# A two-block transformer kernel: expert tiles reordered by token half, the convolution begun among them, the first half's tail placed beside the inverse transform, the lag net without divisions between layers, keys before queries

**Profile.** The page is one execution under the profiler, slowest core; times in us unless marked ns, Lnnn a source line. Parts: engine busy times, 40 slices in busy tenths (PEclk is TensorE's granted clock), DMA queues, the critical chain, the costliest instruction groups (busy, mean ns, idle before and its releaser), DMA issues.

```text
span 364.6 us, 4490 instructions
## 1 busy us (share of the span) xinstructions
PE 314.7 (86%) x1632; PEld 177.5 (49%) x1644; DVE 235.8 (65%) x403; ACT 141.4 (39%) x235; POOL 108.6 (30%) x144
## 2 busy tenths in 40 slices
PE   1329878979989999989999999999989999899864
PEld 0105655633333444646864455556545556466732
DVE  1577798999989631365695455554757767753583
ACT  2013534541667677421455355553361110012240
POOL 5750100571661223100002212222002877900141
PEclk9999999999999999969699999999999999999998
DMA  7939500185000000000000000000000000000001
GB/s 254 317 91 426 233 0 0 23 138 102 1 3 2 3 3 0 2 0 2 0 1 2 0 0 3 0 0 2 1 2 0 0 2 0 0 0 0 3 0 58
DMA packets 6269, 15.23 MB, mean 42 GB/s; under 512 B 1384, under 2 KB 3816, under 8 KB 5608
## 3 DMA queue, kind: packets, MB, share of 16 engines
q1 hardware_dynamic: 5685, 14.41, 13.0%
q0 software_dynamic: 512, 0.53, 0.6%
q10 hardware_dynamic: 51, 0.01, 0.0%
HBM read 12.01 MB, written 0.52 MB: 34 GB/s over the span
## 4 chain that ended last, share of the span: by engine, by line
PE 66%; DVE 15%; POOL 7%; ACT 4%; DMA 4%; issue 3%; SPq 0%; DVEq 0%; POOLq 0%; ACTq 0%
PE ps L302 64%; DMA xc<-emb,idx_s 2%; DVE rw L1504 2%; POOL xc L393 2%; DMA arena<-arena 1%; PE ps L544 1%; DVE arena L1484 1%; POOL arena L518 1%; PE ps L959 1%; DVE xc L1308 1%; DVE st L1307 1%; DVE xc L1704 1%; POOL share L518 1%; DVE share L1474 1%; POOL share L519 1%
## 5 line engine op out<-in xcount | busy, mean ns | idle before, releaser
L1504 DVE TENSOR_REDUCE rw<-ps 128x1 f32<-128x512 f32 (+2 forms) x80 | 45.6, 627 | 5.9 <-PE ps L302 5.5
L1168 ACT ACTIVATE arena<-ps 128x1024 f32<-128x1024 f32 (+3 forms) x48 | 37.6, 812 | 28.7 <-PE ps L302 28.2
L302 PE MATMUL ps<-arena 96*128 96x512 bf16 (+7 forms) x192 | 42.9, 328 | 3.0 <-DVE rw L1504 1.9
L302 PE MATMUL ps<-bfc_s 128*128 128x512 bf16 (+2 forms) x168 | 42.9, 359 | 0.4 <-issue 0.2
L302 PE MATMUL ps<-xs,e_hi 128*128 128x512 f32 x96 | 41.3, 430 | 0.0
L1573 DVE TENSOR_TENSOR arena<-ps,arena 128x512 f32<-128x512 f32 x48 | 33.0, 691 | 11.6 <-ACT arena L1194 11.3
L302 PE MATMUL ps<-xs,e_lo 128*128 128x512 f32 x96 | 39.4, 410 | 0.0
L1194 ACT ACTIVATE arena<-ps 128x512 f32<-128x512 f32 x48 | 28.7, 598 | 26.5 <-PE ps L302 22.9
L302 PE MATMUL ps<-share,tu_s 128*128 128x384 f32 x96 | 32.5, 488 | 0.0
L302 PEld LDWEIGHTS ps<-arena 96*128 96x128 bf16 (+1 forms) x192 | 15.8, 98 | 30.4 <-DVE rw L1504 14.8
L302 PE MATMUL ps<-share,rp 128*128 128x256 f32 x14 | 8.5, 712 | 21.9 <-DVE share L1339 12.5
(11 more groups left out here) (256 smaller groups left out, 490.1 us busy)
## 6 DMA issues: line engine op xcount, KB each, us to landing
arena<-arena SPq DMA_DIRECT2D x24, 96.0 KB, 2.8
w<-wpack SPq DMA_DIRECT2D x1, 2089.0 KB, 10.5
arena<-tm SPq DMA_DIRECT2D x2, 1024.0 KB, 5.8
arena<-epack SPq DMA_DIRECT2D x1, 1540.0 KB, 11.1
arena<-rope SPq DMA_DIRECT2D x1, 1024.0 KB, 13.4
tu_s<-tu SPq DMA_DIRECT2D x2, 512.0 KB, 12.0
tk_s<-tk SPq DMA_DIRECT2D x2, 512.0 KB, 13.5
rp<-rpack SPq DMA_DIRECT2D x1, 678.5 KB, 4.0
```

What stands on the lines that cost most here:

```text
L302: return nc.tensor.matmul(o, l, r, start=start, stop=stop, **kw)
L1168: nc.scalar.activation(pt[:, n % PT_SLOTS, :, lo:512], ps[:, bank:bank + 2, lo:512], ACT.Exp, scale=HD ** -0.5).then_inc(S("exp_done"), 1)
L1504: V.tensor_reduce(top_view(m, part)[:, at:at + len(heads), i], src, AXX, ALU.max, negate=True).then_inc(S("ring_read"), 1)
```

**Old kernel.**

| | before |
|---|---|
| median of 3 runs | 364.33 us (363.55 to 367.49) |
| time of the profiled execution | 366.29 us |
| span of the profile | 364.6 us |
| mean granted TensorE clock | 0.976 |
| PE busy | 314.7 us (86%), 1632 instructions |
| DVE busy | 235.8 us (65%), 403 |
| ACT busy | 141.4 us (39%), 235 |
| POOL busy | 108.6 us (30%), 144 |
| chain that ended last | PE 66%, DVE 15%, POOL 7%, ACT 4%, DMA 4%, issue 3% |

**Computes.**

```python
h = W[x] + pe                                        # 2 x 1024 x 64
h = h + linear_attention(layernorm(h))               # 8 heads; elu(q)+1, elu(k)+1, context = k^T v
h = h + block(layernorm(h))                          # causal softmax attention, then 8 experts, top 2
h = h + gated_convolution(layernorm(h))
h = h + layernorm(h) @ weight.T + bias

# experts, on 2048 tokens (all eight computed, weighted, summed)
for e in range(8):
    out = out + weights[:, e:e+1] * ((silu(flat @ w1[e].T) * (flat @ w3[e].T)) @ w2[e].T)   # hidden 170

# gated convolution, D1 = 192
u = silu(x @ u_w.T + u_b);  v = silu(x @ v_w.T + v_b)
a = rpe(idx)     # lag net: 3 layers  h = relu(h / (rms(h) + 1e-8)) @ lw[i].T + lb[i], then an output layer
out = irfft(rfft(a, 2n) * rfft(v, 2n))[:n]
out = (u * out) @ o_w.T + o_b
r = (x - out) @ t_w.T + t_b
x + silu(r / (rms(r) + 1e-8))
```

**Change tried.** The lag net keeps its layer values undivided: each layer multiplies its bias with the running root (`scale_r`) instead, and one reciprocal is left, after the last layer; the whole net now stands ahead of the embedding in VectorE's order, and the zeroing of `geo` with it. The keys are projected ahead of values and queries, the queries in two halves, and the addition of `bproj` to `h` moves from VectorE to GpSimd. The expert steps go through both sequences' first halves before the second halves; the first half's expert sum, third norm, transposes, four v tiles and folds are put among the expert steps 9 to 15. The first two spectra and one u tile stand between the last expert sum and the second half's transposes; the first stream's spectra of all four frequency tiles come ahead of the others. Output and residual projection of the first half are put beside the inverse's units 2 and 3, and its norms beside the second half's. Several runs of `keep_warm` (matmuls whose result is not used) are removed or resized. The weight columns of `kv1` are laid out to match.

```diff
+SPECS = [(kt, 0) for kt in range(NK)] + [(kt, x) for kt in range(NK) for x in (1, 2)]
+SPEC_BANKS = (0, 2, 0, 2, 4, 0, 2, 4, 0, 2, 4, 0)
+UV = ([("v", t) for t in V_TILES[0:4]] + [("u", 0)] + [("v", t) for t in V_TILES[4:8]] +
+      [("u", t) for t in range(1, NT)])
+UV_BANKS = (5, 5, 5, 5, 6, 4, 6, 4, 6) + (6,) * 7
+EARLY_V = ((13, 0), (13, 1), (13, 2), (14, 0))
+O3_BANKS = ((6, 6), (7, 6))
...
     nc.gpsimd.memset(va1[:, :, P:P + 1], 1.0).then_inc(S("constants"), 1)
-    pool.wait_ge(S("qmin"), 1)
+    pool.wait_ge(S("n1"), 2)
+    pool.wait_ge(ld_w, 16)
+    nc.gpsimd.tensor_tensor(h[:].rearrange("p j b c -> p j (b c)"), h[:].rearrange("p j b c -> p j (b c)"),
+                            spread(W("bproj"), 1, NT), ALU.add).then_inc(S("constants"), 1)
...
-        pool.wait_ge(S("t3_mean"), a + 1)
-        nc.gpsimd.tensor_tensor(st[:, 3, 8 * a:8 * a + 8], st[:, 1, 8 * a:8 * a + 8], halves[:], ALU.pow).then_inc(S("t3_root"), 1)
+    pool.wait_ge(S("t3_mean"), 1)
+    nc.gpsimd.tensor_tensor(st[:, 3, 0:8], st[:, 1, 0:8], halves[:], ALU.pow).then_inc(S("t3_root"), 1)
...
-        if i == LAYERS - 1:
-            pe.wait_ge(ld_bf, 16)
-            keep_warm(2, 7)
...
-    transposes(sq, 2, S("n1"), S("T1"))
-    pe.wait_ge(ld_w, 16)
-    for c in range(2):
-        pe.wait_ge(S(("xT1_lo", "xT1_hi")[c]), 1)
-        mm(ps[:, 4 + c], W("q1"), xT[:, c * 512:(c + 1) * 512]).then_inc(S("q1"), 1)
-    KVB = (0, 1, 2, 3)
-    for j in range(NT):
-        mm(ps[:, KVB[j // 2], (j % 2) * 256:(j % 2 + 1) * 256], xT[:, j * P:(j + 1) * P], W("kv1")).then_inc(S("kv1"), 1)
-    keep_warm(6, 6)
     pe.wait_ge(S("r_act"), LAYERS + 1)
     nc.tensor.transpose(ps[:, 7, 0:P], rh[:, 3, 0:P], idt[:])
     nc.tensor.transpose(ps[:, 7, P:2 * P], rh[:, 3, P:2 * P], idt[:]).then_inc(S("r_T"), 1)
+    pe.wait_ge(ld_bf, 16)
+    pe.wait_ge(S("first_centred"), 1)
+    keep_warm(14, 6)
...
+    for x in range(2):
+        for j in range(NT):
+            if x == 0 and j % 4 == 0:
+                pe.wait_ge(S(("xT1_lo", "xT1_hi")[j // 4]), 1)
+            ins = mm(ps[:, 2 * x + j // 4, (j % 4) * P:(j % 4 + 1) * P], xT[:, j * P:(j + 1) * P],
+                     W("kv1", x * P, (x + 1) * P))
+            if j % 4 == 3:
+                ins.then_inc(S("kv1"), 1)
+    for c in range(2):
+        mm(ps[:, 4 + c], W("q1"), xT[:, c * 512:(c + 1) * 512]).then_inc(S("q1"), 1)
...
-        b, hf = t // 2, t % 2
+        b, hf = t % 2, t // 2
...
+        if n == 8:
+            pe.wait_ge(S("n3_centred"), 1)
+        if n == 10:
+            pe.wait_ge(S("xT3"), 2)
+        if n == 12:
+            pe.wait_ge(S("uv_silu"), 4)
...
+    def early_experts_out():
+        pe.wait_ge(S("zsum"), 2 * NPAIR)
+        pe.wait_ge(S("zpair"), 2 * NPAIR)
+        experts_out(0, 0, 5)
+        experts_out(0, 1, 5).then_inc(S("moe"), 1)
...
             else:
                 pe.wait_ge(S("zsum"), SUMMED)
+                experts_out(1, 0, 4)
...
+    def third_transposes(a, bank):
+        pe.wait_ge(S("n3"), a + 1)
+        for j in range(4):
+            ins = nc.tensor.transpose(ps[:, bank, j * P:(j + 1) * P], x1[:, 4 * a + j].rearrange("p b c -> p (b c)"), idt[:])
+        ins.then_inc(S("T3"), 1)
...
-            if (n, n3) == (ALL_PAIRS - 1, 2):
-                for early in (0, 2, 1):
-                    experts_out(early)
...
+            if (n, n3) == (9, 0):
+                early_experts_out()
+            if (n, n3) == (11, 1):
+                pe.wait_ge(S("zpair"), 10)
+                third_transposes(0, 5)
+            if (n, n3) in EARLY_V:
+                k = EARLY_V.index((n, n3))
+                if k == 0:
+                    pe.wait_ge(S("bias_pieces"), 1)
+                    pe.wait_ge(S("zpair"), 12)
+                    pe.wait_ge(S("xT3"), 2)
+                else:
+                    pe.wait_ge(S("uv_silu"), k)
+                uv(k)
...
     last_experts_out()
-    keep_warm(22, 6)
-    transposes(x1, 2, S("n3"), S("T3"))
...
-    pe.wait_ge(S("bias_pieces"), 1)
-    for n in range(NT):
-        if n >= 2:
...
-        uv(n)
-    pe.wait_ge(S("uv_silu"), NT)
-    uv(NT)
...
-        kt, x = n // STREAMS, n % STREAMS
-        if n < 3:
-            pe.wait_ge(S("folded"), (4, 8, 10)[n])
-        if n >= 3:
-            pe.wait_ge(S("prd"), 2 * (n - 2))
...
+    def spectrum(n):
+        kt, x = SPECS[n]
+        if n >= 4:
+            pe.wait_ge(S("folded"), (4, 8, 10)[x])
+        last = [m for m in range(n) if SPEC_BANKS[m] == SPEC_BANKS[n]]
+        if last:
+            pe.wait_ge(S("prd"), 2 * (last[-1] + 1))
...
-                ins = mm(ps[:, 2 * (n % 3) + s, 0:384], tu_s[:, s, u, kt * P:(kt + 1) * P],
-                         vsum[:, s, u] if x == 2 else veo[:, s, x, u], start=(u == 0), stop=(u == NU - 1))
+                ins = mm(ps[:, SPEC_BANKS[n] + s, 0:384], tu_s[:, s, u, kt * P:(kt + 1) * P],
+                         vsum[:, s, u] if x == 2 else veo(s, x, u), start=(u == 0), stop=(u == NU - 1))
         ins.then_inc(S("spec"), 1)
-        if 1 <= n < NT:
-            pe.wait_ge(S("uv_silu"), NT + n)
-            uv(NT + n)
+    pe.wait_ge(ld_u, 32)
+    pe.wait_ge(S("folded"), 4)
+    spectrum(0)
+    uv(4)
+    spectrum(1)
+    third_transposes(1, 4)
+    pe.wait_ge(S("xT3"), 4)
+    uv(5)
+    for k in range(6, 9):
+        pe.wait_ge(S("uv_silu"), k - 1)
+        uv(k)
+    for n in range(2, len(SPECS)):
+        if n == 4:
...
             pe.wait_ge(S("inv_read"), unit - 1)
...
-    pe.wait_ge(S("uv_silu"), 2 * NT)
-    output_projection(0, 0)
-    output_projection(0, 1)
+        if unit == 2:
+            pe.wait_ge(S("uv_silu"), 2 * NT)
+            output_projection(0, 0)
+            output_projection(0, 1)
+    output_projection(1, 0)
     back_transposes(NB * NU - 1)
-    output_projection(1, 0)
-    residual_projection(0)
     output_projection(1, 1)
     residual_projection(1)
-    keep_warm(24, 7)
     last_projection(0)
-    keep_warm(4, 7)
+    keep_warm(10, 7)
...
-    act.wait_ge(S("qmin"), 1)
-    nc.scalar.activation(qf1[:], tmp[:], ACT.Exp).then_inc(S("qexp"), 1)
...
+    for c in range(2):
+        act.wait_ge(S("qmin"), c + 1)
+        nc.scalar.activation(qf1[:, c * 512:(c + 1) * 512], tmp[:, c * 512:(c + 1) * 512], ACT.Exp).then_inc(S("qexp"), 1)
...
-        nc.scalar.copy(tmp[:, 0:384], ps[:, 2 * (unit % 2), 0:384]).then_inc(S("inv_even"), 1)
...
+    y_columns(2 * NB * NU - 2)
+    y_columns(2 * NB * NU - 1)
+    branch_silu(0)
     next_function(ACT.Sqrt)
...
-    for a in range(2):
-        act.wait_ge(S("h_var"), a + 1)
-        nc.scalar.activation(st[:, 3, 8 * a:8 * a + 8], st[:, 2, 8 * a:8 * a + 8], ACT.Sqrt).then_inc(S("h_std"), 1)
+    last_square(0)
+    branch_square(1)
+    act.wait_ge(S("t3_mean"), 2)
+    nc.scalar.activation(st[:, 3, 8:16], st[:, 1, 8:16], ACT.Sqrt).then_inc(S("t3_root"), 1)
+    next_function(ACT.Silu)
+    branch_silu(1)
+    next_function(ACT.Sqrt)
+    last_square(1)
...
-    def square(i):
-        dve.wait_ge(S("r_h"), i + 1)
-        if i >= 1:
-            dve.wait_ge(S("r_ss"), i)
+    V.memset(geo[:], 0.0).then_inc(S("geo_constants"), 1)
+    dve.wait_ge(S("geo_constants"), 1)
+    V.memset(geo[:, 0, :, R:R + 1], 2.0).then_inc(S("geo_constants"), 1)
+    scale_r = tmp[:, 0:2 * P]
+    def rpe_layer(i):
+        if i == 0:
+            dve.wait_ge(S("r_h"), 1)
         V.tensor_tensor(rh[:, 1], rh[:, 0], rh[:, 0], ALU.mult).then_inc(S("r_sq"), 1)
-    def normalise(i):
+        if i < LAYERS:
+            V.tensor_scalar(rh[:, 3], rh[:, 0], 0.0, None, ALU.max).then_inc(S("r_act"), 1)
         dve.wait_ge(S("r_rms"), i + 1)
-        step(V.tensor_scalar(rh[:, 2], rh[:, 2], 1e-8, None, ALU.add))
-        step(V.reciprocal(rh[:, 2], rh[:, 2]))
-        V.scalar_tensor_tensor(out=rh[:, 3], in0=rh[:, 0], scalar=0.0, in1=rh[:, 2], op0=ALU.max,
-                               op1=ALU.mult).then_inc(S("r_act"), 1)
+        if i == 0:
+            V.tensor_scalar(scale_r, rh[:, 2], 1e-8, None, ALU.add).then_inc(S("r_scale"), 1)
+        else:
+            V.scalar_tensor_tensor(out=scale_r, in0=scale_r, scalar=1e-8, in1=rh[:, 2], op0=ALU.mult,
+                                   op1=ALU.add).then_inc(S("r_scale"), 1)
+        dve.wait_ge(S("r_scale"), i + 1)
+        if i < LAYERS:
+            dve.wait_ge(S("r_lin"), i + 1)
+            step(V.scalar_tensor_tensor(out=rh[:, 0], in0=scale_r, scalar=RP("b%d" % i), in1=ps[:, 1, 0:2 * P],
+                                        op0=ALU.mult, op1=ALU.add))
+        else:
+            step(V.reciprocal(scale_r, scale_r))
+            V.scalar_tensor_tensor(out=rh[:, 3], in0=rh[:, 0], scalar=0.0, in1=scale_r, op0=ALU.max,
+                                   op1=ALU.mult).then_inc(S("r_act"), 1)
     def embed(a):
...
-    V.scalar_tensor_tensor(out=qf1[:], in0=qps, scalar=0.0, in1=qf1[:], op0=ALU.max, op1=ALU.add).then_inc(S("qf1"), 1)
     dve.wait_ge(S("r_T"), 1)
-    dve.wait_ge(S("constants"), CONSTANTS["geo_ones"])
```

(216 more changed lines are left out.)

206 lines of the change are left out of this document (69 added, 137 removed).

**Predicted.** Bounds: VectorE's chain at the front, TensorE then GpSimd at the spectra, dependent half-tensor steps at the end. Savings 5 + 9.5 + 4.5 = 19 us give 345.5 us from 364.3, range 337 to 355 (8 in 10).

**Outcome.** The kernel now needs 2.8% less time.

The changed kernel takes 355.89 us in the median of 4 runs (354.31 to 356.88), beside 365.77 us for the kernel before in the same comparison: ratio 0.9721, 95% interval 0.9683 to 0.9758. It is faster by about 10 us, half of the 19 us forecast, and 0.9 us outside the range.

What follows compares the result with a forecast made beforehand.

Steps and rivals of the forecast that it cites:

- The front: Start of the kernel, bounded by a chain of VectorE steps: changes there were to save about 5 us.
- The reciprocal of the undivided lag net: Lag net ending about when the first embedding slice lands: with its neighbours, 2 to 3 us were to leave the path.
- keys ahead of queries: Attention's projections: taking the 1,024-wide query steps from in front of the context product was to save 1.5 us.
- The bias addition: Addition at the front, moved from VectorE to GpSimd: 1.14 us listed among the savings.
- The expert stage: Expert tiles: work inserted among them, including four v tiles at 3.2 us, was to lengthen them by 6 us.
- From the last expert sum to the inverse: Norm, tiles and spectra: 44 to 45 us expected instead of 60, less 6 us of lengthened experts, about 9.5 us gained.
- some 12 us of GpSimd and VectorE work: Work said to follow the last spectrum; most was to disappear as GpSimd starts 8 us earlier relative to TensorE.
- GpSimd's total a floor: Spectra: GpSimd's total, about twice two rows of 10.1 and 8.0 us, was said to remain a floor.
- The norm's gap: Gap at the norm before the remaining tiles: two spectra and a u tile were to fill it.
- The end: From the first residual step, 21.7 us for two halves: some 4.5 us were to go, despite two more table loads.

**Why the prediction was wrong, and where it was right.**

The main cause: of the 9.9 us between the two profiles, 5.9 were won at the front and 4.5 in the inverse and the end, and the reordering of experts, norm and spectra in between, on which 9.5 us of the forecast rested, won nothing that the runs can show: what it saved in TensorE's work at the spectra it paid among the experts and in waits. With the front alone the kernel took 360.45 us, with front and end but the old middle 355.96, and with everything 355.89 (ratios 0.984, 0.971 and 0.972 to the kernel before).

**The front, forecast 5 us.** It gave 5.9, right in size, but its parts were not those forecast. The reciprocal of the undivided lag net ended at 20.3 us, as the first embedding slice arrived, and brought the first norm forward 2.5 us, as forecast. Between the first norm and the step behind the context product, which went from 43.3 to 37.5 us, a further 3.3 us were won, where 1.5 was said for keys ahead of queries. No run parts this gain, and the order of the keys is not all of it: in the chain of the kernel before, 1.4 us of the lag net's steps (L1415 to L1422) stood between the queries' step (L1411) and the context's, and they now run while TensorE projects the keys.

```profile
40.83 1.13 DVE share L1411
41.97 0.34 DVE share L1415
42.33 0.30 DVE share L1417
42.77 0.19 DVE share L1422
43.36 0.20 DVE cbd L1426
```

The bias addition moved to GpSimd, forecast at its full 1.14 us, brought 0.1 to 0.2: TensorE was transposing and projecting beside it in the kernel before.

**The expert stage, forecast to grow by 6 us.** It grew by 6.0. Four v tiles cost about 0.8 us each, the norm's transposes 0.6 and a wait of 0.6 ahead of them, the early sum's products 1.8, the wait for GpSimd 1.55, and the slow clock behind that wait about 1.6: some 9.5 us in all. Against them, 3.6 us of the sum's products and a wait left the end of the stage. With the early sum one hidden tile later the slow stretch was gone, yet only 0.85 us were won, since a wait for the norm's scaled rows grew by 0.7 us and another idle time of 0.7 us came up; that kernel took 353.44 us.

**From the last expert sum to the inverse, forecast to fall from 60 to 44 or 45 us: the step that failed.** From the last weighting to the last spectral sum it fell from 59.5 to 51.3 us. The prediction took the chain of waits to say that TensorE had finished its spectra at 303.7 us and that some 12 us of GpSimd and VectorE work followed, most of which would vanish with an earlier start. But the chain had only left TensorE there: the timeline shows spectra until 311.4 us, and 5.6 us behind them. That tail is still there, 6.2 us: 1.35 until VectorE is done with the sum before, 1.8 for the last spectrum's products, 2.1 for two additions on GpSimd and 1.0 for the last sum, one after the other however early GpSimd began. The prediction also made GpSimd's total a floor. It was not: from the first v tile to the end of the last spectrum TensorE was busy for 34.87 of 34.88 us, at 3.4 us for a spectrum and a u tile, and leaving 8.0 us of GpSimd's additions out changed the time by nothing measurable (355.54 us). GpSimd did count in another way: beside its wide addition VectorE's last sum but one took 2.23 us, and 0.95 with that addition left out, which moved the inverse 1.26 us forward.

What the middle did save was TensorE work moved into other places: 9.1 us less in its stage. The experts took 6.0 of it, the gap of the norm 1.0, and idle time 3.3, where the stage had 0.6 before. The norm's gap did not shrink although half of the norm was already done. The second half's addition began at 260.2 us before, behind the first half's steps on VectorE, and at 260.6 after, behind the expert sum's last products, of which one more (0.9 us) now stands there. The first v tile followed at 266.8 and 267.8; in the changed kernel the scaled rows were ready at 265.5, but the transposes began at 266.5, behind the second of the spectra put into the gap. The gap now holds two spectra and a u tile, about 6 us of work that is missing later. With the spectra's banks turned so that the inverse could start at once the kernel took 354.42 us, and its trace shows 0.9 us of the 3.3 won, as the next wait, for the last sums, stood 2.4 us behind it.

**The end, forecast 4.5 us.** The runs with the front alone and with front and end differ by 4.5 us (360.45 and 355.96), and the stage from the first inverse product to the end is 4.5 us shorter. Two more table loads did not undo it. The figure is good to about 1 us, as the clock differs: from the inverse product that waits for the last sum to the end of the kernel, the trace with the front alone takes 48.7 us, the one with front and end 44.5, and the kernel before 47.5.

**The clock.** TensorE had no product to run for 3.26 us ahead of the inverse, and the granted clock was 0.53 and 0.63 over the next four microseconds, so mostly the lower of its two levels (1.2 and 2.4 GHz): 28 matmul instructions took 10.96 us, where the kernel before ran 16 in 5.16, which would be 9.0. The prediction had no term for these 1.9 us. Before, an idle time of 1.8 us in the same place left the clock at 1.00. By the Trainium skill, "TensorE: Matmul & The Clock Gate", section "What's actually happening", the array's clock is passed at half rate when the engine has been idle and in full when it has been busy; this trace agrees, with 0.53 behind the idle 3.26 us.

**What to carry to other kernels.**

A chain of waits names one path, and the point where it leaves an engine is not where that engine's work ends: before counting what follows as a tail, look in the timeline for the last instruction of the kind. Work moved out of one stretch in which TensorE is full into another in which it is full costs there what it saves here, and it adds waits. Here only the norm's gap took work, 6 us of it, for almost nothing. But a gap made by a chain of small steps on other engines stays as long as that chain. Doing one half's tail beside the other half's transform paid about 4.5 us, and taking divisions and wide steps from a chain that all else waits for 5.9.

**What the hardware showed beside this.**

VectorE's addition of two 1,024-wide operands from SBUF took 2.83 us while GpSimd's 768-wide addition ran, and 1.22 us with that left out (groups by form, the changed kernel, then the one without GpSimd's wide additions):

```profile
L1800 DVE TENSOR_TENSOR h<-h,x 128x1024 f32<-128x1024 f32 x1 | 2.8, 2831 | 0.0
```

```profile
L1781 DVE TENSOR_TENSOR arena<-arena,share 128x768 f32<-128x768 f32 x4 | 3.8, 949 | 2.1 <-POOL share L538 2.1
L1800 DVE TENSOR_TENSOR h<-h,x 128x1024 f32<-128x1024 f32 x1 | 1.2, 1215 | 0.0
```

The four sums of L1781 went from 1.51 to 0.95 us each as well. The longest of them, 2.23 us from 301.86 us on, ended 0.80 us behind GpSimd's addition (301.48 to 303.29). The Trainium skill, "SBUF — State Buffer", section "Who interferes with whom", states that a VectorE instruction with two SBUF inputs contends with a GpSimd instruction that reads SBUF; the runs agree, with these numbers. Of all this, only that longest sum lay on the path: it held the inverse up by 1.26 us. The clock fell behind idle times of 3.26 us, 2.37 us (with the banks turned) and 1.98 us (without GpSimd's wide additions: 1.00 for the first 1.3 us of the inverse, then 0.51), behind 4.5 us with 2.96 of work, and not behind one of 1.80 us nor with 4.10 us of work in 4.7 (with the sum one tile later).
